# Causal attention of a four-layer kernel: keys widened to 8 head slots, score products on 64x64 array tiles

## The chip, the cores and the metric

One launch runs on the 8 NeuronCores of one Trainium2 chip. Each core takes 16 of the 128 sequences (8 tiles of 128 rows, two sequences of 64 tokens to a tile) and the cores exchange nothing. The metric is the device time in microseconds (us) of the slowest core; the median of several runs counts.

## The reference

Four residual layers over `x` (128 sequences, 64 tokens, 128 features): causal cross attention with 16 heads of 8, a mixture of 8 experts with the best 2 per token, a perceiver attention with 16 heads of 64, and a feed-forward layer with ternary weights. The change touches the first:

```python
qh, kh, vh = (proj(q, wq, bq), proj(k, wk, bk), proj(v, wv, bv))     # 16 heads of 8
score = jnp.einsum('bhtd,bhsd->bhts', qh, kh) / jnp.sqrt(jnp.float32(n_d))
causal = jnp.tril(jnp.ones((T, T), bool))
score = jnp.where(causal, score, -jnp.inf)
attn = jax.nn.softmax(score, axis=-1)
out = jnp.einsum('bhts,bhsd->bhtd', attn, vh)
...
x = x + jnp.tanh(g_xattn[0]) * _L0_xattn_ref(_layernorm(x, axis=-1), ctx_1024, ctx_1024, ...)
```

## The kernel before

Everything is written by hand: each engine has one program, the order in it is the order of execution, and semaphores join the engines. `causal_attention` is a software pipeline over steps s = 0 to 15; an item with lag k treats tile t = s - k. There are 8 tiles, numbered 0 to 7, and most buffers have two turns (`b = t % 2`).

The way of one tile t:

- Lag 0. DVE takes the layer norm's sums (L338, L370, L372); GpSimd (POOL) makes `rstd` with a power (L444); DVE writes `z` (L404).
- Lag 1. PE turns `z` and the context rows (L581, L583), ACT copies them (L487, L488), PE makes the key, query and value projections (L612, L613, L617), and ACT copies them out as `kT` (L501), `qT` (L505) and `v_wide` (L508). In `kT` the 128 partitions are 16 heads times 8 features, and the columns are the 128 key rows of the tile, 64 of each sequence.
- Lag 2. POOL widens the keys (L432): `k_wide` has one slot of 128 columns for each of the 16 heads, in which all other heads' partitions are zero (`kT` times `head_mask`).
- Lag 3. PE makes the scores. PSUM bank `ps_s[g]` holds 8 heads times 64 keys, rows are the queries. First a 128x128 product lays down the causal mask (L531, bf16, 512 columns), then for each sequence q a product adds the scores (L535): the stationary operand is `qT` of that sequence (all 128 partitions, 64 columns), the moving one 8 slots of `k_wide` times that sequence's 64 keys (512 columns, f32); it writes 64 PSUM rows. Bank 0 is finished and signalled before bank 1 is begun; before the mask of bank g PE waits until DVE has read that bank for the tile ahead (`below_done`). DVE takes the maximum (L346, `peak`) and the difference (L350, `below`) of each bank.
- Lag 3 also: ACT takes the exponential (L495). In steps 3 to 12 DVE writes the low half of one part of the later layers' weights (L299, `w_l`), ACT the high half (L294).
- Lag 4. PE turns the weights of the softmax (L564), ACT copies them (L473), PE multiplies with the values (L598), DVE divides by the sums (L389, L394). Lag 5: PE turns `o` (L546), ACT copies it (L466), PE makes the output product (L587, L588), DVE adds it to `xres` (L361) and takes the next layer norm's sums. Lags 6 to 8: `r_z` (L413), its turn (L573), ACT's copies (L480, L481), POOL's low half (L439), the routing logits (L555, L382).

Within a step PE's order is: scores (lag 3), turn of `o`, logits, turn of the probabilities (lag 4), turn of `r_z`, turn of `z`, output product, value product, projections. DVE's is: sums of x, peak and below (lag 3), `w_l`, `xres`, sums, logits, `o`, `z`, `r_z`. POOL's is: `k_wide` (lag 2), `z_rows`, `rstd` (lag 0), `r_rstd` (lag 5); so `k_wide` of tile t - 1 comes right behind `rstd` of tile t + 1.

After the last step DVE routes the tokens (from L711), POOL gathers the experts' rows (L823), and the experts, the perceiver and the ternary layer follow.

Of the kernel before, what the change touches and what calls it, by code (L numbers as in the profile page):

```python
# [16 lines left out]
P = 128  # L17
CORES = 8
B, S, D = 128, 64, 128
NT = B * S // P // CORES  # L20
UN = 4
EPS = 1e-5
H0, D0 = 16, 8
E, I = 8, 512
H1, D1 = 16, 64
INNER = H1 * D1
# [25 lines left out]
ALU = mybir.AluOpType  # L52
# [29 lines left out]
def setup(m, a, bank):  # L82

    ident = m.sb("ident", [P, P])
    ident_b = m.sb("ident_b", [P, P], BF16)
    causal = m.sb("causal", [P, S], BF16)
    head_mask = m.sb("head_mask", [P, H0])
    half_pow = m.sb("half_pow", [P, 16])
    ones_row = m.sb("ones_row", [1, P])
    gate_cols = m.sb("gate_cols", [P, 4])  # L90
    tanhs = m.sb("tanhs", [P, 4])
    before = m.sb("before", [P, P], BF16)
    ones_b = m.sb("ones_b", [P, P], BF16)
    first_key = m.sb("first_key", [P, E])
    multiples = m.sb("multiples", [P, E])
    in_front = m.sb("in_front", [P, E, E])

    count = m.sb("count", [P, P])
    count_round = m.sb("count_round", [P, NB])
    row_no = m.sb("row_no", [P, 1])  # L100
    filled, picked, gates_in, tanhs_done, counted, counts_copied = (
        m.sem(n) for n in ("filled", "picked", "gates_in", "tanhs_done", "counted", "counts_copied"))

    def count_tensor(pe):

        all_ready(pe)
        pe.matmul(bank[:, 0:P], ones_b[:], before[:], start=True, stop=True)
        pe.matmul(bank[:, P:P + 1], before[:], ones_b[:, 0:1], start=True, stop=True).then_inc(counted, 1)

    def count_vector(dve):  # L110
        dve.wait_ge(counted, 1)
        dve.tensor_copy(count[:], bank[:, 0:P]).then_inc(counts_copied, 1)
        dve.tensor_scalar(count_round[:], bank[:, 0:NB], ROUND, None, ALU.add).then_inc(counts_copied, 1)
        dve.tensor_copy(row_no[:], bank[:, P:P + 1]).then_inc(counts_copied, 1)

    def gpsimd(pool):
        pool.memset(half_pow[:], -0.5).then_inc(filled, 1)
        pool.memset(ident[:], 0.0).then_inc(filled, 1)
        pool.wait_ge(filled, 2)
        pool.affine_select(out=ident[:], in_=ident[:], compare_op=ALU.not_equal, fill=1.0,  # L120
                           base=0, pattern=[[-1, P]], channel_multiplier=1).then_inc(picked, 1)
        pool.memset(head_mask[:], 1.0).then_inc(filled, 1)
        pool.memset(ident_b[:], 0.0).then_inc(filled, 1)
        pool.memset(causal[:], 0.0).then_inc(filled, 1)
        pool.wait_ge(filled, 5)
        pool.affine_select(out=ident_b[:], in_=ident_b[:], compare_op=ALU.not_equal, fill=1.0,
                           base=0, pattern=[[-1, P]], channel_multiplier=1).then_inc(picked, 1)

        for h in range(2):
            c = causal[h * S:(h + 1) * S, :]  # L130

            pool.wait_ge(picked, 2 + h)
            pool.affine_select(out=c, in_=c, compare_op=ALU.is_ge, fill=FAR, base=0,
                               pattern=[[-1, S]], channel_multiplier=1).then_inc(picked, 1)

        pool.wait_ge(picked, 4)
        pool.affine_select(out=head_mask[:], in_=head_mask[:], compare_op=ALU.is_ge, fill=0.0,
                           base=0, pattern=[[-D0, H0]], channel_multiplier=1).then_inc(picked, 1)
        pool.wait_ge(picked, 5)
        pool.affine_select(out=head_mask[:], in_=head_mask[:], compare_op=ALU.is_ge, fill=0.0,  # L140
                           base=D0 - 1, pattern=[[D0, H0]], channel_multiplier=-1).then_inc(picked, 1)
        pool.memset(ones_row[:], 1.0).then_inc(filled, 1)

    def routing_constants(pool):
        pool.memset(before[:], 1.0).then_inc(filled, 1)
        pool.memset(ones_b[:], 1.0).then_inc(filled, 1)
        pool.memset(in_front[:], 1.0).then_inc(filled, 1)
        for e in range(E):
            pool.memset(first_key[:, e:e + 1], float(E - e)).then_inc(filled, 1)
            pool.memset(multiples[:, e:e + 1], float(P * e)).then_inc(filled, 1)  # L150
        pool.wait_ge(filled, ALL_FILLED)

        pool.affine_select(out=before[:], in_=before[:], compare_op=ALU.is_gt, fill=0.0,
                           base=0, pattern=[[1, P]], channel_multiplier=-1).then_inc(picked, 1)
        pool.affine_select(out=in_front[:], in_=in_front[:], compare_op=ALU.is_gt, fill=0.0,
                           base=0, pattern=[[1, E], [-1, E]], channel_multiplier=0).then_inc(picked, 1)

    ALL_FILLED, BASIC, ALL_PICKED = 9 + 2 * E, 6, 8

    def load(act):  # L160
        act.dma_start(gate_cols[:], a["gates"].rearrange("(a n) -> a n", a=1).partition_broadcast(P)).then_inc(gates_in, 16)

    def scalar(act):
        act.wait_ge(gates_in, 16)
        act.activation(tanhs[:], gate_cols[:], ACT.Tanh).then_inc(tanhs_done, 1)

    def basic_ready(eng):

        eng.wait_ge(filled, BASIC)
        eng.wait_ge(picked, BASIC)  # L170

    def all_ready(eng):

        eng.wait_ge(filled, ALL_FILLED)
        eng.wait_ge(picked, ALL_PICKED)

    stage = Stage()
    stage.ident, stage.ident_b, stage.causal, stage.head_mask, stage.half_pow = ident, ident_b, causal, head_mask, half_pow
    stage.ones_row, stage.tanhs, stage.before, stage.ones_b, stage.first_key = ones_row, tanhs, before, ones_b, first_key
    stage.multiples, stage.in_front, stage.tanhs_done = multiples, in_front, tanhs_done  # L180
    stage.gpsimd, stage.load, stage.scalar, stage.basic_ready = gpsimd, load, scalar, basic_ready
    stage.all_ready, stage.routing_constants = all_ready, routing_constants
    stage.count, stage.count_round, stage.row_no, stage.counts_copied = count, count_round, row_no, counts_copied
    stage.count_tensor, stage.count_vector = count_tensor, count_vector
    return stage


def causal_attention(m, banks, c, a, xres, ctx_rows, context_mv, context_rstd, z_rows, z_out, logits, w_h, w_l):
# [18 lines left out]
    cT = m.sb("cT", [P, 2, 2, 2, S])  # L207
    qT = m.sb("qT", [P, UN, P])
    kT = m.sb("kT", [P, 2, P])
    k_wide = m.sb("k_wide", [P, 2, H0, P])  # L210

    v_wide = m.sb("v_wide", [P, UN, 2, H0 // 2, 2 * D0 + 2])
    peak = m.sb("peak", [P, 2, H0])
# [4 lines left out]
    o = m.sb("o", [P, 2, D])  # L218
# [11 lines left out]
    ps_s, ps_pT = banks[4:6], banks[6:8]  # L230
# [193 lines left out]
    def gpsimd(pool):  # L424
        for s in range(NT + LAGS):
            if live(s, 2):

                t, b = s - 2, s % 2
                pool.wait_ge(qk_copied, 2 * (t + 1))
                if t >= 2:  # L430
                    pool.wait_ge(scores_done, 2 * (t - 1))
                pool.tensor_tensor(  # L432
                    k_wide[:, b], kT[:, b:b + 1, :].broadcast_to([P, H0, P]),
                    c.head_mask[:].rearrange("p (h o) -> p h o", o=1).broadcast_to([P, H0, P]),
                    ALU.mult).then_inc(k_widened, 1)
            if live(s, 7):
                t, kt = s - 7, (s - 7) % UN
# [3 lines left out]
            if live(s, 0):  # L441
                t, b = s, s % 2
                pool.wait_ge(norm_steps, 3 * (t + 1))
                pool.tensor_tensor(rstd[:, b, :], var_eps[:, b, :], c.half_pow[:, 0:1], ALU.pow).then_inc(rstd_done, 1)  # L444
            if live(s, 5):
                t, b, kt = s - 5, (s - 5) % 2, (s - 5) % UN
# [67 lines left out]
    def tensor(pe):  # L514
        c.basic_ready(pe)
        for s in range(NT + LAGS):
# [6 lines left out]
            if live(s, 3):  # L523

                t, b, kt = s - 3, (s - 3) % 2, (s - 3) % UN
                pe.wait_ge(k_widened, t + 1)
                pe.wait_ge(qk_copied, 2 * (t + 1))
                for g in range(2):
                    if t >= 1:
                        pe.wait_ge(below_done, 2 * t - 1 + g)  # L530
                    pe.matmul(ps_s[g][:], c.ident_b[:],  # L531
                              c.causal[:].rearrange("p (o n) -> p o n", o=1).broadcast_to([P, 8, S]),
                              start=True, stop=True, skip_group_check=True)
                    for q in range(2):
                        mm = pe.matmul(ps_s[g][q * S:(q + 1) * S, :], qT[:, kt, q * S:(q + 1) * S],  # L535
                                       k_wide[:, b, 8 * g:8 * g + 8, q * S:(q + 1) * S],
                                       start=False, stop=True, skip_group_check=True)
                    mm.then_inc(scores_done, 1)
            if live(s, 5):
                t, b = s - 5, (s - 5) % 2  # L540
                pe.wait_ge(o_done, t + 1)
# [5 lines left out]
            if live(s, 8):  # L547
                t, kt = s - 8, s % UN
# [7 lines left out]
            if live(s, 4):  # L556
                t, b = s - 4, s % 2
# [1226 lines left out]
```

## Time and profile before

| | |
|---|---|
| median of 3 runs | 416.84 us (415.09 to 418.25) |
| the profiled execution, its own time | 417.95 us |
| span of its slowest core (core 2), first to last instruction | 416.1 us |
| spans of the other cores | 410.8 to 414.2 us |
| mean granted TensorE clock of core 2 | 0.901 |
| busy on core 2: PE, DVE, ACT, POOL | 326.7, 297.8, 258.5, 203.7 us |
| attention stage on core 2 | from the start to 90.7 us |

The profile shows the slowest core, core 2. Between the span and the execution's own time lie 1.85 us. Times in the trace are counted from the first instruction. An instruction's line is a line of the kernel. PE is the matmul engine, PEld its weight loads, POOL is GpSimd. The granted clock is the share of TensorE's full 2.4 GHz; in a stretch at 0.50 it runs at 1.2 GHz.

### The profile page before, as it was taken

The numbers are of one execution on the slowest core, as the hardware profiler recorded it, in microseconds if no ns is written. First come the engines' busy times: TensorE is split into PE (matmuls) and PEld (weight loads), VectorE is DVE, ScalarE is ACT, GpSimd is POOL, SyncE is SP. The second block draws the span as 40 slices with busy tenths as digits, with TensorE's granted clock in tenths as the row PEclk, the third lists the DMA queues.
The fourth block names the chain that finished last, engine by engine and source line by source line (L and its number), as shares of the span: only waits on it lengthen the run. The fifth ranks groups of instructions, "written<-read, shape, count | busy, mean of one in ns | idle before, by whom it ended". The sixth has DMA issues, their size and how long they took to land.

```text
span 416.1 us, 8327 instructions; the slowest of 8 cores (410.8 to 416.1 us)
## 1 busy us (share of the span) xinstructions
PE 326.7 (79%) x2701; PEld 225.0 (54%) x2735; DVE 297.8 (72%) x696; ACT 258.5 (62%) x676; POOL 203.7 (49%) x225
## 2 busy tenths in 40 slices
PE   1869989840389999805779999999999999989652
PEld 1445555730257777602446667666676776756531
DVE  3499988779549777624577776778888887775564
ACT  1346765551346666303689897897979798876332
POOL 4733775244533432045756565766667555430230
PEclk9997999755599999965899999999999999999885
DMA  6311322355212134100000000000000000000000
GB/s 179 137 49 49 97 55 88 96 133 187 27 38 53 52 53 39 33 25 8 13 0 15 2 13 2 14 1 16 2 8 13 2 8 1 2 8 3 6 6 21
DMA packets 12224, 16.16 MB, mean 39 GB/s; under 512 B 1955, under 2 KB 9254, under 8 KB 12182
## 3 DMA queue, kind: packets, MB, share of 16 engines
q1 hardware_dynamic: 9718, 12.53, 10.1%
q0 software_dynamic: 1248, 2.56, 3.8%
q10 hardware_dynamic: 1216, 0.53, 0.5%
q8 instruction: 24, 0.39, 0.4%
q14 instruction: 18, 0.15, 0.1%
HBM read 13.05 MB, written 2.56 MB: 38 GB/s over the span
## 4 chain that ended last, share of the span: by engine, by line
PE 47%; ACT 16%; issue 12%; DVE 12%; POOL 9%; DMA 3%; ACTq 0%; another core or an unknown queue 0%; POOLq 0%; DVEq 0%
PE bank L1284 4%; ACT probs L1100 4%; POOL perceiver_rnorm L1062 4%; PE bank L843 4%; PE bank L844 4%; PE bank L1321 4%; PE bank L845 3%; ACT perceiver_q_diag L1085 3%; PE bank L535 3%; PE bank L871 2%; PE bank L1242 2%; PE bank L1211 2%; PE bank L1222 2%; POOL attention_k_wide L432 2%; ACT perceiver_squares L1111 2%
## 5 line engine op out<-in xcount | busy, mean ns | idle before, releaser
L1062 POOL TENSOR_TENSOR perceiver_rnorm<-perceiver_square_sums,half_pow 128x8 f32<-128x8 f32 x48 | 82.9, 1736 | 42.7 <-DVE perceiver_square_sums L1205 42.3
L1205 DVE TENSOR_REDUCE perceiver_square_sums<-perceiver_squares 128x8 f32<-128x512 f32 x48 | 31.5, 681 | 32.8 <-ACT perceiver_squares L1111 29.0
L1100 ACT ACTIVATE probs<-bank,perceiver_neg_peak 128x128 f32<-128x128 f32 x128 | 45.4, 372 | 0.4
L823 POOL DMA_INDIRECT experts_rows_blk<-z_out,row_of x23 | 22.2, 964 | 38.4 <-PE bank L853 26.0
L1321 PE MATMUL bank<-perceiver_kT,perceiver_q_diag 128*128 128x128 f32 x256 | 35.4, 281 | 3.9 <-ACT probs L1100 3.3
L1184 DVE SCALAR_TENSOR_TENSOR perceiver_qk_n<-perceiver_rnorm,bank 128x512 f32<-128x512 f32 x48 | 31.8, 680 | 8.4 <-POOL perceiver_rnorm L1062 8.4
L1111 ACT ACTIVATE perceiver_squares<-bank 128x512 f32<-128x512 f32 x48 | 27.7, 617 | 14.3 <-PE bank L1212 14.3
L1211 PE MATMUL bank<-w_l,perceiver_z_h 128*128 128x512 bf16 x80 | 31.6, 395 | 4.4 <-POOL perceiver_z_l L1056 2.6
L1321 PEld LDWEIGHTS bank<-perceiver_kT,perceiver_q_diag 128*128 128x128 f32 x256 | 31.1, 191 | 7.1 <-issue 6.3
L432 POOL TENSOR_TENSOR attention_k_wide<-attention_kT,head_mask 128x2048 f32<-128x2048 f32 x8 | 28.9, 3610 | 3.8 <-ACT attention_qT L505 3.7
L1212 PE MATMUL bank<-w_h,perceiver_z_l 128*128 128x512 bf16 x77 | 30.5, 396 | 0.0
L1085 ACT ACTIVATE perceiver_q_diag<-bank,perceiver_qk_gain 64x512 f32<-64x512 f32 x32 | 21.8, 682 | 13.3 <-PE bank L1242 12.8
L1100 ACT ACTIVATION_READ_ACCUMULATOR probs<-bank,perceiver_neg_peak 128x1 f32 x128 | 26.8, 210 | 0.0
L1044 POOL DMA_INDIRECT perceiver_expert_y<-sorted_y,slot x16 | 15.9, 992 | 22.0 <-DMA sorted_y<-experts_rows_blk 18.4
L915 DVE TENSOR_TENSOR experts_hid<-experts_gate,bank 128x512 f32<-128x512 f32 x23 | 16.8, 732 | 12.2 <-ACT experts_gate L900 7.6
L1222 PE MATMUL bank<-ident,perceiver_qk_n 128*128 128x128 f32 x128 | 21.2, 289 | 5.4 <-ACT perceiver_q_diag L1085 5.4
L1136 DVE TENSOR_REDUCE perceiver_neg_peak<-bank 128x4 f32<-128x512 f32 x32 | 21.8, 682 | 4.9 <-PE bank L1323 4.9
L1263 PEld LDWEIGHTS bank<-probsT,perceiver_v 128*64 128x64 f32 x512 | 17.5, 137 | 13.6 <-issue 12.7
L1210 PE MATMUL bank<-w_h,perceiver_z_h 128*128 128x512 bf16 x61 | 24.2, 396 | 0.3 <-issue 0.2
L1145 DVE TENSOR_TENSOR probs_n<-probs,perceiver_rsum 128x512 f32<-128x512 f32 x32 | 22.9, 716 | 1.1
L1117 ACT COPY probsT<-bank 128x512 f32<-128x512 f32 x32 | 19.5, 609 | 6.4 <-PE bank L1309 6.2
L1263 PE MATMUL bank<-probsT,perceiver_v 128*64 128x64 f32 x512 | 22.0, 228 | 0.7 <-ACT probsT L1117 0.7
(250 smaller groups left out, 908.8 us busy)
## 6 DMA issues: line engine op xcount, KB each, us to landing
attention_raw<-split_w SPq DMA_DIRECT2D x16, 480.0 KB, 3.7
sorted_y<-experts_rows_blk SPq DMA_DIRECT2D x23, 64.0 KB
ternary_raw<-tern_w SPq DMA_DIRECT2D x1, 768.0 KB, 5.2
z_out<-z_rows SPq DMA_DIRECT2D x8, 64.0 KB, 2.5
perceiver_w_out<-perc_out SPq DMA_DIRECT2D x1, 512.0 KB
out<-xres SPq DMA_DIRECT2D x8, 64.0 KB, 1.5
experts_rows_blk<-z_out,row_of POOLq DMA_INDIRECT x23
ctx_rows<-ctx ACTq DMA_DIRECT2D x1, 320.0 KB, 6.3
```

The costliest lines, as they stand in the source:

```text
L432: pool.tensor_tensor(k_wide[:, b], kT[:, b:b + 1, :].broadcast_to([P, H0, P]), c.head_mask[:].rearrange("p (h o) -> p h o", o=1).broadcast ...
L1062: pool.tensor_tensor(rnorm[:, b], square_sums[:, b], c.half_pow[:, 0:8], ALU.pow).then_inc(rnorm_done, 1)
L1085: act.activation(q_diag[r, hb, :, :, h * S:(h + 1) * S], ps_t[r, :].rearrange("p (u q n) -> p u q n", u=4, q=2), ACT.Identity, scale=qk_ga ...
L1100: act.activation(probs[:, b, u], ps_s[:, u * P:(u + 1) * P], ACT.Exp, bias=neg_peak[:, b, u:u + 1], accum_out=sums[:, b, u:u + 1]).then_in ...
L1111: act.square(squares[:, b], ps_kq[b][:]).then_inc(squared, 1)
L1184: dve.scalar_tensor_tensor(qk_n[:, b].rearrange("p (h d) -> p h d", d=D1), rnorm[:, b].rearrange("p (h o) -> p h o", o=1).broadcast_to([P, ...
L1205: dve.reduce_sum(square_sums[:, b], squares[:, b].rearrange("p (h d) -> p h d", d=D1), AX.X).then_inc(reduced, 1)
L1211: pe.matmul(out, s_h, w_l[:, cols], start=False, stop=False)
L1212: return pe.matmul(out, s_l, w_h[:, cols], start=False, stop=True)
L1222: mm = pe.transpose(ps_t[:, u * P:(u + 1) * P], qk_n[:, 1 + g % 2, u * P:(u + 1) * P], c.ident[:])
L1263: mm = pe.matmul(ps_o[h * D1:(h + 1) * D1, u * S:(u + 1) * S], v[:, g % 4, u * P + h * D1:u * P + (h + 1) * D1], probsT[:, b, u, h * S:(h ...
L1321: pe.matmul(ps_s[:, u * P:(u + 1) * P], q_diag[:, hb, u, q], kT[:, b, u], start=u == 0, stop=False, skip_group_check=True)
```

## The change

`k_wide` gets 8 slots instead of 16. Slot j now holds head j in partitions 0 to 63 and head 8 + j in partitions 64 to 127, so `head_mask` has 8 columns and is built in two halves of 64 partitions (four selections on POOL instead of two; PE's first wait and the later count of selections grow by two). The score products contract 64 partitions instead of 128: heads 0 to 7 (g = 0) use the upper half of the array's rows, heads 8 to 15 the lower, and each goes to its own bank as before. Both masks are laid down first; then come the four products in the order (q 0, g 0), (q 0, g 1), (q 1, g 0), (q 1, g 1); each writes 512 columns of 64 PSUM rows. Bank 0 is signalled behind the third product, bank 1 behind the fourth. The number of products, their columns, and everything else stay.

```diff
-    head_mask = m.sb("head_mask", [P, H0])
+    head_mask = m.sb("head_mask", [P, HG])
...
+        for g in range(2):
+            half = head_mask[g * S:(g + 1) * S, :]
+            pool.wait_ge(picked, 4 + 2 * g)
+            pool.affine_select(out=half, in_=half, compare_op=ALU.is_ge, fill=0.0,
+                               base=0, pattern=[[-D0, HG]], channel_multiplier=1).then_inc(picked, 1)
+            pool.wait_ge(picked, 5 + 2 * g)
+            pool.affine_select(out=half, in_=half, compare_op=ALU.is_ge, fill=0.0,
+                               base=D0 - 1, pattern=[[D0, HG]], channel_multiplier=-1).then_inc(picked, 1)
+        pool.wait_ge(picked, MASKED)
...
-    k_wide = m.sb("k_wide", [P, 2, H0, P])
+    k_wide = m.sb("k_wide", [P, 2, HG, P])
...
                 pool.tensor_tensor(
-                    k_wide[:, b], kT[:, b:b + 1, :].broadcast_to([P, H0, P]),
-                    c.head_mask[:].rearrange("p (h o) -> p h o", o=1).broadcast_to([P, H0, P]),
+                    k_wide[:, b], kT[:, b:b + 1, :].broadcast_to([P, HG, P]),
+                    c.head_mask[:].rearrange("p (h o) -> p h o", o=1).broadcast_to([P, HG, P]),
                     ALU.mult).then_inc(k_widened, 1)
...
                     pe.matmul(ps_s[g][:], c.ident_b[:],
                               c.causal[:].rearrange("p (o n) -> p o n", o=1).broadcast_to([P, 8, S]),
                               start=True, stop=True, skip_group_check=True)
-                    for q in range(2):
-                        mm = pe.matmul(ps_s[g][q * S:(q + 1) * S, :], qT[:, kt, q * S:(q + 1) * S],
-                                       k_wide[:, b, 8 * g:8 * g + 8, q * S:(q + 1) * S],
+                for q in range(2):
+                    for g in range(2):
+                        rows = slice(g * S, (g + 1) * S)
+                        mm = pe.matmul(ps_s[g][q * S:(q + 1) * S, :], qT[rows, kt, q * S:(q + 1) * S],
+                                       k_wide[rows, b, :, q * S:(q + 1) * S],
                                        start=False, stop=True, skip_group_check=True)
-                    mm.then_inc(scores_done, 1)
+                        if q == 1:
+                            mm.then_inc(scores_done, 1)
```

## Rows read from the trace of the kernel before

**Rows 1.** Windows of core 2: length, busy us (instructions) of PE, PEld, DVE, ACT, POOL, PEclk, DMA share, GB/s.
```profile
28.00:36.00 8.00, 7.24 (x50) 4.11 (x52) 7.69 (x12) 3.62 (x8) 3.65 (x3) 0.60 0.22 63
36.00:44.00 8.00, 8.00 (x73) 4.62 (x69) 7.76 (x19) 4.89 (x12) 3.07 (x4) 0.97 0.20 64
```

**Rows 2.** Chain that ended last, 12 to 25 us: start us, us, what.
```profile
12.46 3.61 POOL attention_k_wide L432
...
16.58 3.57 POOL attention_k_wide L432
```

**Rows 3.** Timeline of DVE: start us, us, line, operation, count, idle before it and releaser.
```profile
10.23 0.35 DVE L404 TENSOR_SCALAR attention_z<-xres,attention_mean_var,attention_rstd 128x128 f32<-128x128 f32 x1 [0.67 <-POOL attention_rstd L444]
...
16.61 3.62 DVE L404 TENSOR_SCALAR attention_z<-xres,attention_mean_var,attention_rstd 128x128 f32<-128x128 f32 x1 [3.45 <-POOL attention_rstd L444]
...
20.36 0.67 DVE L346 TENSOR_REDUCE attention_peak<-bank 128x8 f32<-128x512 f32 x1
...
28.82 0.67 DVE L346 TENSOR_REDUCE attention_peak<-bank 128x8 f32<-128x512 f32 x1
...
37.29 0.67 DVE L346 TENSOR_REDUCE attention_peak<-bank 128x8 f32<-128x512 f32 x1
...
39.92 1.15 DVE L299 TENSOR_TENSOR w_l<-attention_raw,w_h 128x960 bf16<-128x960 f32 x1
...
43.07 0.67 DVE L346 TENSOR_REDUCE attention_peak<-bank 128x8 f32<-128x512 f32 x1
...
45.71 1.96 DVE L299 TENSOR_TENSOR w_l<-attention_raw,w_h 128x960 bf16<-128x960 f32 x1
...
49.92 0.67 DVE L346 TENSOR_REDUCE attention_peak<-bank 128x8 f32<-128x512 f32 x1
...
56.93 0.69 DVE L346 TENSOR_REDUCE attention_peak<-bank 128x8 f32<-128x512 f32 x1 [0.51 <-PE bank L535]
...
65.30 0.69 DVE L346 TENSOR_REDUCE attention_peak<-bank 128x8 f32<-128x512 f32 x1 [1.38 <-PE bank L535]
```

**Rows 4.** Timeline of POOL, same columns.
```profile
5.21 0.57 POOL L444 TENSOR_TENSOR attention_rstd<-attention_var_eps,half_pow 128x1 f32<-128x1 f32 x1 [1.48 <-DVE attention_var_eps L372]
...
25.01 3.61 POOL L432 TENSOR_TENSOR attention_k_wide<-attention_kT,head_mask 128x2048 f32<-128x2048 f32 x1
...
43.04 3.61 POOL L432 TENSOR_TENSOR attention_k_wide<-attention_kT,head_mask 128x2048 f32<-128x2048 f32 x1
```

**Rows 5.** POOL's groups by line and form: count, busy us, mean ns, idle before.
```profile
L299 POOL TENSOR_TENSOR w_l<-attention_raw,w_h 128x960 bf16<-128x960 f32 x3 | 5.9, 2005 | 0.0
```

**Rows 6.** Timeline of PE, columns as in DVE's.
```profile
16.13 0.61 PE L531 MATMUL bank<-causal,ident_b 128*128 128x512 bf16 x1 [0.45 <-POOL attention_k_wide L432]
16.67 1.98 PE L535 MATMUL bank<-attention_k_wide,attention_qT 128*64 128x512 f32 x4
18.58 0.61 PE L531 MATMUL bank<-causal,ident_b 128*128 128x512 bf16 x1
...
40.97 0.38 PE L531 MATMUL bank<-causal,ident_b 128*128 128x512 bf16 x1
41.27 1.08 PE L535 MATMUL bank<-attention_k_wide,attention_qT 128*64 128x512 f32 x4
42.29 0.39 PE L531 MATMUL bank<-causal,ident_b 128*128 128x512 bf16 x1
...
43.62 0.33 PE L546 MATMUL bank<-ident,attention_o 128*128 128x128 f32 x1
...
47.64 0.38 PE L531 MATMUL bank<-causal,ident_b 128*128 128x512 bf16 x1
...
52.48 0.30 PE L581 MATMUL bank<-ident,attention_z 128*128 128x128 f32 x1 [0.88 <-ACT attention_r_zT L480]
```

**Rows 7.** The chain of waits, as in the second group, at 47 us.
```profile
47.13 0.22 PE bank L613 x2
```

**Rows 8.** A window of core 5, columns as in the first group.
```profile
60.00:68.00 8.00, 6.83 (x63) 5.09 (x63) 5.07 (x14) 4.28 (x13) 3.59 (x4) 0.81 0.21 63
```

More of the change, by code:

```diff
@@ L23 @@
 H0, D0 = 16, 8
+HG = H0 // 2
 E, I = 8, 512
@@ L134, in gpsimd @@
                                pattern=[[-1, S]], channel_multiplier=1).then_inc(picked, 1)
[L136 to L141, printed above, removed]
+        for g in range(2):
[7 more added lines that the diff above has]
+        pool.wait_ge(picked, MASKED)
         pool.memset(ones_row[:], 1.0).then_inc(filled, 1)
@@ L156, in routing_constants @@
                            base=0, pattern=[[1, E], [-1, E]], channel_multiplier=0).then_inc(picked, 1)
-    ALL_FILLED, BASIC, ALL_PICKED = 9 + 2 * E, 6, 8
+    ALL_FILLED, BASIC, MASKED, ALL_PICKED = 9 + 2 * E, 6, 8, 10
     def load(act):
@@ L169, in basic_ready @@
         eng.wait_ge(filled, BASIC)
-        eng.wait_ge(picked, BASIC)
+        eng.wait_ge(picked, MASKED)
     def all_ready(eng):
```

## The prediction, made before the changed kernel ran

> **What bounds the kernel now.** I first read the table of windows to see which engine is full in the attention stage, the only one that the change touches (it ends at 90.7 us on core 2). From 36 to 44 us PE is busy for all 8.00 us and DVE for 7.76; from 28 to 36 us DVE has 7.69, PE 7.24 at a granted clock of 0.60 [rows 1]. So two engines are nearly full there, and shortening one alone would soon meet the other. Which one ends last is read step by step: the chain of waits for the start, then the timelines of DVE, POOL and PE.
>
> *Steps 2 to 4, DVE behind POOL.* In the chain the first `k_wide` stands from 12.46 us, and a second one from 16.58 [rows 2]. In DVE's timeline the `z` of 10.23 us takes 0.35 us, but that of 16.61 takes 3.62, and it ends when the `k_wide` beside it ends [rows 2, 3]. It has the same shape, so for 3.3 us it did not compute: DVE stood while POOL worked. It happens three times in all, in steps 2, 3 and 4 (the `k_wide` of step 3's, at 25.01 us, is among the rows [rows 4]). That they meet follows from the order of POOL: `rstd` of tile t + 1 and then at once `k_wide` of tile t - 1, while DVE waits for that `rstd`. Later `r_rstd` stands between the two, and `z` comes first. The maxima of tiles 0, 1 and 2 start at 20.36, 28.82 and 37.29 us, 8.5 us apart, and wait for nothing but their own engine [rows 3].
>
> *Steps 5 to 8, PE and DVE together.* From the mask at 40.97 us to the next tile's at 47.64 are 6.67 us, all of it PE work [rows 6]. DVE's steps (43.07 to 49.92) take 6.85 us; in them `w_l` takes 1.96 us at 45.71, against 1.15 at 39.92, because the `k_wide` of 43.04 runs until 46.65 [rows 3, 4]. Then PE ends last: the maxima of 56.93 and 65.30 us wait for the scores, 0.51 and 1.38 us, and PE itself idles 0.88 us at 52.48 for a copy of ACT [rows 3, 6].
>
> **The change, part by part.**
>
> *`k_wide` with 1024 columns for 2048.* 3.61 us now [rows 4]. Half of it is 1.81; from the line through POOL's 960 columns in 2.005 us [rows 5] and 2048 in 3.61, 1024 cost 2.10. I take 1.9, nearer to the half, as the 960-column form writes another type. Each `k_wide` is 1.7 us shorter (1.5 to 1.8).
>
> *Score products.* One bank's mask and pair of products take 1.32 us at the full clock (40.97 to 42.29), two banks 2.65 (to 43.62); of each 1.32, the mask has 0.30 and the pair 1.02 [rows 6]. That a pair already runs side by side is read so: an f32 product of 128 columns takes 0.22 us of PE [rows 7], so one of 512 takes about 0.88, and two in turn 1.76, while the pair takes 1.02. Afterwards the four products lie on four different quarters of the array and the two halves of rows write different banks. If all four run side by side, a tile takes two masks and one such turn: at most 0.30 + 0.32 + 1.02 = 1.64, so 1.0 us less. In the cold start a bank takes 2.45 (16.13 to 18.58), its mask 0.54 [rows 6]: 0.54 + 2.45 = 2.99 for a tile, where 4.9 would be due now. No row shows products on two halves of rows; the ends are nothing saved, or 1.0, and below nothing (second rival). I take 1.0, since the two halves of columns do overlap.
> The Trainium skill (TensorEngine Tiling (Array Packing), Theoretical Speedup) gives up to 2x for a dimension of at most 64; the pair here, 1.02 against 1.76, bears that out for columns, and by the same rule for rows the products of a tile would fall from 2.04 to 1.02.
>
> *Waits that come with it.* Bank 0 is now signalled at the end of the four products. DVE gets its first bank 0.3 us later after the scores begin (1.64 against 1.32), and the second 1 us earlier, which is worth nothing as DVE is then busy with the first. Also no product starts before DVE has read both banks of the tile ahead; behind that wait stand all of PE's later items of the step. The cover: `w_l`, which follows the last `below`, starts at 39.92 us, and the next scores only at 40.97 [rows 3, 6], so 1.0 us is spare there. If it is gone, one bank's reading by DVE, about 1.4 us, would stand open, on PE's path.
>
> *Head mask.* Two more selections on POOL, some 0.3 us each. POOL idles 1.48 us before its first `rstd` at 5.21 us [rows 4], which waits for the input; they cost nothing. Without that cover it would be 0.6 us once.
>
> *The sum, by the start of each tile's maximum on DVE* (now 20.36, 28.82, 37.29, 43.07, 49.92, 56.93, 65.30 [rows 3]).
> Tile 0: `k_wide` ends at 12.46 + 1.9 = 14.36. PE idled 0.45 us for it before 16.13 [rows 6], so it can start at 15.68, and the scores end near 15.68 + 2.99 = 18.67: 1.65 earlier. The `z` beside it is released at about 15 us, before the second `k_wide` can begin, and loses nothing.
> Tile 1: `z` of tile 3 still meets a `k_wide`, 1.7 shorter: 3.35 earlier. Tile 2: the same with `z` of tile 4: 5.05 earlier (32.2 us).
> Tile 3: PE's items between two scores stay as they are, and it has its scores at 37.9 to 38.1: 5.0 earlier.
> Tile 4: DVE needs 6.85 - 0.81 (the `w_l` no longer held) = 6.04, PE 6.67 - 1.0 = 5.67, so DVE is late: 5.8 earlier.
> Tiles 5 and 6: PE is late here. The maximum of 56.93 follows its scores' first mask by the 1.4 us of a bank, so that mask is at 55.5, 7.9 after 47.64; the next maximum that waits, at 65.30, is 8.4 later. These steps of PE (the idle for ACT included, which stays) take 6.9 and 7.4 then. Following PE's masks from 36.2 (tile 3) over 41.9, 48.7 and 56.1, plus 1.64, gives 50.4 and 57.8: 6.5 and 7.5 earlier.
> Tile 7: one more `w_l` beside a `k_wide` is freed of its hold, at most the 0.81 of above; I take 0.3. Sum 7.8 us.
>
> From the last maximum to the end nothing is changed. Weight parts are fetched as buffers come free, and routing, experts and the later layers start on data, so they move up together. What comes off is the clock: PE's step has slack in it where it had none, and its granted clock already falls in this stretch on other cores: core 5 has 0.81 from 60 to 68 us [rows 8], which is 3 us at the lower level, 1.5 us of work lost. I take one such fall more, 1.3 us. The gain is 6.5 us: 417.95 - 6.5 = 411.45 for the profiled execution, which lies 1.1 us above the median of 416.84, so **410.3 us** as a median.
>
> **The rivals.**
> *First, the halves of rows do not run side by side* but two pairs follow each other. Then a tile takes 0.30 + 0.32 + 2.04 = 2.66, as now, and DVE gets its first bank 1.3 us later than now. Tile 0 gains nothing (15.68 + 0.54 + 2.45 + 1.9 is 20.6), the two `z` give 3.4, PE's steps nothing, and the last hop takes 1.3 back: 2.1 to 2.5 us, 414.5. For it: no row with two halves of rows. Against it: the overlap of the halves of columns.
> *Second, and on the other side, three turns for four products.* The products now change the half of rows first. If only the halves of rows exclude each other and PE keeps its order, (q 0, g 1) waits for (q 0, g 0), (q 1, g 0) runs beside it, and (q 1, g 1) waits again: 3 x 1.02 + 0.62 = 3.7 a tile, 1.0 more than now. Tile 0 is 2 us later, the `z` give 3.4 back, five steps in which PE is late cost 5, the last hop about 1: 4.5 us slower, 421.3. It decides wherever PE ends last, from tile 3 on.
> *Third, the clock.* If TensorE ran at 1.2 GHz for half of the time from 37 to 65 us, PE's work would be some 40% longer there: PE needs 7.3 us a step on the average after the change, so 4 x 2.9 = 11.7, less the 7.8 won: 3.9 slower, 420.7. Against it: at the lower level a step of PE holds no gaps, and after such a stretch the clock rose in the rows (0.60 in 28 to 36 us, then 0.97 [rows 1]).
> The Trainium skill (TensorE: Matmul & The Clock Gate, The HAM clock gate) says that the throttled state is the default and that activity releases it; the rows of 28 to 44 us agree, and by that rule the change, which makes PE less busy, would give this rival's 420.7.
>
> **How the numbers follow.** The forecast, 407.5 to 412.5, has 0.66: 7.8 without any loss to the clock, down to a `k_wide` of 2.1 us and two falls. More than that (other cores, whose `z` comes free more often) 0.06. First rival 0.16, second 0.06, third 0.06. The range takes in the forecast, the greater gain down to 406 and the first rival up to 415.5. About 1% of 416.84, 4.2 us, is what a measurement can tell from no change: under 412.7 lie the forecast and the greater gain, less a little at the edge, 0.69; between 412.7 and 421 the first rival, that edge and half of the second and third, 0.25; above 0.06.
>
> **What the profile after would show.** `k_wide` in 1.8 to 2.1 us. The `z` of steps 3 and 4 in as much, that of step 2 in 0.35. Four products of a tile within 1.1 us from first start to the next operation, behind two masks 0.2 to 0.3 apart. No `w_l` of DVE over 1.3 us. Routing begins near 84 us instead of 90.7, and from there to the end the time is as now. The prediction is wrong if the four products take 2 us or more, if the masks wait for `below`, if the granted clock is low through most of 37 to 60 us, or if the stages behind attention do not start earlier with it.

## The result, and the profile after

The changed kernel takes 410.65 us (median of 4 runs, 410.14 to 411.49) against 415.96 us for the kernel before (4 runs): ratio 0.9853, 95% interval 0.982 to 0.9886. Timed again beside the later experiments it had 0.9865 (0.9826 to 0.9904). The ratios are taken over the runs in the faster of two states that executions here show, the medians over all runs, so the two need not agree exactly. The forecast was 410.3, made from 416.84 for the kernel before; against the 415.96 of this comparison the gain is 5.3 us where 6.5 was forecast. The profiled execution took 410.5 us, the slowest core's span is 407.7 us, and that is core 0 now. Core 2, which was the slowest before, needs 404.9.

The spans of three cores after:

```profile
core 0: 407.7 us, clock 0.898
...
core 2: 404.9 us, clock 0.910
...
core 5: 404.6 us, clock 0.910
```

DVE's timeline on core 0, with `z` now on L408, `peak` on L350, `w_l` on L303 and the first routing instruction on L718. It answers to [rows 3]:

```profile
16.73 0.35 DVE L408 TENSOR_SCALAR attention_z<-xres,attention_mean_var,attention_rstd 128x128 f32<-128x128 f32 x1 [1.74 <-POOL attention_rstd L448]
20.34 0.69 DVE L350 TENSOR_REDUCE attention_peak<-bank 128x8 f32<-128x512 f32 x1 [3.07 <-PE bank L541]
...
25.09 1.91 DVE L408 TENSOR_SCALAR attention_z<-xres,attention_mean_var,attention_rstd 128x128 f32<-128x128 f32 x1 [0.31 <-POOL attention_rstd L448]
27.13 0.67 DVE L350 TENSOR_REDUCE attention_peak<-bank 128x8 f32<-128x512 f32 x1
...
33.93 0.67 DVE L350 TENSOR_REDUCE attention_peak<-bank 128x8 f32<-128x512 f32 x1
...
39.84 0.69 DVE L350 TENSOR_REDUCE attention_peak<-bank 128x8 f32<-128x512 f32 x1
...
42.50 1.15 DVE L303 TENSOR_TENSOR w_l<-attention_raw,w_h 128x960 bf16<-128x960 f32 x1
...
52.35 0.69 DVE L350 TENSOR_REDUCE attention_peak<-bank 128x8 f32<-128x512 f32 x1 [0.52 <-PE bank L541]
...
60.01 0.69 DVE L350 TENSOR_REDUCE attention_peak<-bank 128x8 f32<-128x512 f32 x1 [1.61 <-PE bank L541]
...
84.91 0.22 DVE L718 TENSOR_REDUCE routing_top<-logits 128x8 f32<-128x64 f32 x1
```

POOL's `k_wide` beside the `z` of 25.09 us, to be held against [rows 4], and PE's scores of tile 0 and tile 3, against [rows 6]:

```profile
25.02 1.90 POOL L436 TENSOR_TENSOR attention_k_wide<-attention_kT,head_mask 128x1024 f32<-128x1024 f32 x1
```

```profile
17.36 1.01 PE L535 MATMUL bank<-causal,ident_b 128*128 128x512 bf16 x2
18.31 1.99 PE L541 MATMUL bank<-attention_k_wide,attention_qT 64*64 64x512 f32 x8
20.23 0.47 PE L588 MATMUL bank<-ident,attention_z 128*128 128x128 f32 x1
...
38.18 0.59 PE L535 MATMUL bank<-causal,ident_b 128*128 128x512 bf16 x2
38.70 1.09 PE L541 MATMUL bank<-attention_k_wide,attention_qT 64*64 64x512 f32 x8
39.72 0.33 PE L553 MATMUL bank<-ident,attention_o 128*128 128x128 f32 x1
```

Read them so. `k_wide` takes 1.90 us for 3.61. The `z` of step 2 is free (0.35 us for 3.62), those of steps 3 and 4 are still held, for 1.91 us. A tile's masks and four products take 1.54 us at the full clock (38.18 to 39.72) where two banks took 2.65, and 2.87 in the cold start; the eight records of the four products lie within 1.09 us, so all four quarters of the array work side by side. The `w_l` that took 1.96 us takes 1.15.

Core 0's input came later: its first `k_wide` stands at 14.29 us, against 12.46 on core 2 before. Counted from there, tile 0's to tile 7's maximum come 1.85, 3.5, 5.2, 5.1, 5.9, 6.4, 7.1 and 7.4 us earlier than on core 2 before, and routing 7.65. The span fell by 8.4: these 7.65, less 1.83 for the later start, plus 2.6 because core 2 had 325.4 us from routing to the end and core 0 has 322.8.

### The profile page after: what moved, and what is told of

Read it like the earlier page. It is cut to its first block, busy times and chain, and to the rows that moved or that the text cites. A ratio compares the mean times of both kernels' runs of the same rounds, so it can differ in the third digit from the quotient of the medians.

```text
span 407.7 us, 8363 instructions; the slowest of 8 cores (404.5 to 407.7 us)
## 1 busy us (share of the span) xinstructions
PE 321.5 (79%) x2735; PEld 224.0 (55%) x2735; DVE 289.6 (71%) x696; ACT 258.7 (63%) x676; POOL 188.8 (46%) x227
## 4 chain that ended last, share of the span: by engine, by line
PE 48%; ACT 16%; DVE 12%; issue 12%; POOL 7%; DMA 3%; ACTq 0%; POOLq 0%; DVEq 0%
PE bank L1291 4%; PE bank L850 4%; ACT probs L1107 4%; PE bank L851 4%; POOL perceiver_rnorm L1069 4%; PE bank L852 4%; PE bank L1328 4%; ACT perceiver_q_diag L1092 3%; PE bank L878 2%; PE bank L1249 2%; PE bank L1229 2%; ACT perceiver_squares L1118 2%; PE bank L1217 2%; PE bank L1219 2%; PE bank L1218 2%
## 5 line engine op out<-in xcount | busy, mean ns | idle before, releaser
L1217 PE MATMUL bank<-w_h,perceiver_z_h 128*128 128x512 bf16 x80 | 31.7, 396 | 2.2 <-POOL perceiver_z_l L1063 2.2
L1219 PE MATMUL bank<-w_h,perceiver_z_l 128*128 128x512 bf16 x80 | 31.5, 393 | 0.0
L1107 ACT ACTIVATION_READ_ACCUMULATOR probs<-bank,perceiver_neg_peak 128x1 f32 x128 | 26.8, 210 | 0.0
L1051 POOL DMA_INDIRECT perceiver_expert_y<-sorted_y,slot x16 | 15.9, 992 | 22.0 <-DMA sorted_y<-experts_rows_blk 18.4
L1270 PEld LDWEIGHTS bank<-probsT,perceiver_v 128*64 128x64 f32 x512 | 17.8, 139 | 13.7 <-issue 12.9
L1102 ACT COPY perceiver_v<-bank 128x512 f32<-128x512 f32 x32 | 18.8, 587 | 3.9 <-PE bank L1219 3.5
```

The source lines that it names most:

```text
L1107: act.activation(probs[:, b, u], ps_s[:, u * P:(u + 1) * P], ACT.Exp, bias=neg_peak[:, b, u:u + 1], accum_out=sums[:, b, u:u + 1]).then_in ...
L1217: pe.matmul(out, s_h, w_h[:, cols], start=True, stop=False)
L1219: return pe.matmul(out, s_l, w_h[:, cols], start=False, stop=True)
L1270: mm = pe.matmul(ps_o[h * D1:(h + 1) * D1, u * S:(u + 1) * S], v[:, g % 4, u * P + h * D1:u * P + (h + 1) * D1], probsT[:, b, u, h * S:(h ...
```

## The experiments

All times are compared with the kernel before, run beside them. The last three columns are medians over the 8 cores of one profiled execution, in us: from the first `k_wide` to tile 7's maximum, from there to the first routing instruction, and both together (the stage). Each is a median by itself, so the first two need not add up to the third.

| kernel | ratio (95% interval) | median, before | to tile 7 | behind it | stage |
|---|---|---|---|---|---|
| before | | 416.6 | 60.8 | 16.5 | 77.7 |
| changed | 0.9853 (0.982 to 0.9886) | 410.65, 415.96 | 51.3 | 19.3 | 70.7 |
| keys alone | 1.0352 (1.0291 to 1.0412) | 433.37, 416.63 | 63.6 | 16.4 | 80.0 |
| products alone | 1.0026 (1.000 to 1.0052) | 418.07, 416.63 | 58.4 | 18.7 | 76.7 |
| order by bank | not compared | 411.74 (one run) | 51.8 | 19.3 | 70.7 |
| changed, `z` first | 0.9795 (0.9751 to 0.984) | 408.80, 416.63 | 49.6 | 19.1 | 68.2 |
| before, `z` first | 0.9867 (0.982 to 0.9914) | 411.76, 417.87 | 55.0 | 16.6 | 71.7 |
| same half of rows | 1.0181 (1.0127 to 1.0234) | 424.64, 417.87 | 54.8 | 17.8 | 73.4 |
| keys alone, all rows | 0.9857 (0.9816 to 0.9897) | 411.39, 417.87 | 54.5 | 16.5 | 71.4 |
| `z` and `r_z` first | 0.9805 (0.9763 to 0.9847) | 409.15, 417.87 | 49.1 | 20.3 | 69.0 |
| changed, fillers | 0.9753 (0.9713 to 0.9794) | 406.48, 416.92 | 51.3 | 15.3 | 66.7 |
| changed, `z` first, fillers | 0.9719 (0.9664 to 0.9774) | 404.56, 416.92 | 49.4 | 15.3 | 64.7 |
| changed, again | 0.9865 (0.9826 to 0.9904) | 411.62, 416.92 | 52.4 | 18.6 | 70.6 |
| before, `z` first, fillers | 0.987 (0.9845 to 0.9895) | 410.97, 416.66 | 55.5 | 16.2 | 71.7 |

**Keys alone.** Each bank keeps its mask and its pair together:

```diff
                 for g in range(2):
                     ...mask of bank g...
+                    rows = slice(g * S, (g + 1) * S)
+                    for q in range(2):
+                        mm = pe.matmul(ps_s[g][q * S:(q + 1) * S, :], qT[rows, kt, ...], k_wide[rows, b, :, ...], ...)
+                    mm.then_inc(scores_done, 1)
```

> The keys have 8 slots, but each bank's mask and its two products stay together, bank 0 ahead of bank 1, so that no two halves of rows can overlap. Theory (two engines nearly full, each term only counts where its engine ends last): the holds of z fall from 3.6 to 1.9 us, the maxima of tiles 0 to 2 come 2 to 4.5 us earlier, but from tile 3 on PE's step of 6.7 us ends last and the stage from the first k_wide to the first routing instruction is 2.5 to 3.5 us shorter than before (about 7.7 in the changed kernel on undisturbed cores); time about 413. Rival (the keys are the whole of it, PE has slack): 6 us or more shorter, time as in the changed kernel, near 410.

Both missed: it is 3.5% slower than before, and `z` is not held at all (0.35 us in steps 1 to 7 on every core, where 1.9 was expected). PE's timeline on core 2 says why:

```profile
34.94 1.97 PE L540 MATMUL bank<-attention_k_wide,attention_qT 64*64 64x512 f32 x4
...
45.23 1.08 PE L540 MATMUL bank<-attention_k_wide,attention_qT 64*64 64x512 f32 x4
```

The same pair takes 1.97 us at 35 us and 1.08 at 45. TensorE ran at 1.2 GHz until 42.7 us here, until 41.4 to 42.7 on four cores and until 24.6 to 26.8 on the other four. On the changed kernel the full clock came at 16.9 to 22.4 us. PE was hardly idle in that time (busy 7.37 to 8.00 us of each 8 us window from 12 to 52 us on this core). On core 0 the low level came back at 58.5 us and stayed to 133.6, which made that core's stage 96.8 us. The two cores that were least touched have stages of 73.6 us, 4.1 us shorter than the median of before, where 2.5 to 3.5 was expected.

**Products alone.** `k_wide` and `head_mask` keep 16 slots, of which the products read 8:

```diff
-    k_wide = m.sb("k_wide", [P, 2, HG, P])
+    k_wide = m.sb("k_wide", [P, 2, H0, P])
...
-                                       k_wide[rows, b, :, q * S:(q + 1) * S],
+                                       k_wide[rows, b, 0:HG, q * S:(q + 1) * S],
```

> Products as in the changed kernel, but POOL still writes 16 slots (8 of them unused), so k_wide takes 3.6 us. Theory: the z of steps 2 to 4 are held 3.6 us as before, so nothing is won up to tile 3; PE's shorter step wins 1 to 2 us at tiles 5 and 6; the stage is 1 to 2.5 us shorter than before, time about 414.5. With the keys alone that makes some 4.5 us where both together gave 7.7, so the two need each other. Rival (the products are the whole of it): 5 us or more shorter.

The size missed. At tile 7's maximum 2.4 us are won, though 1.3 of them already at tile 2, where the theory had nothing: the `z` of step 4 is free on five of the eight cores. Behind that maximum 2.2 us are lost again, and the time is that of before. The rival falls. What is lost there is the subject of the fillers, below.

**Order by bank.** The loops over g and q are exchanged.

> The changed kernel with the four products in the order bank 0 (q 0, q 1), bank 1 (q 0, q 1). Theory (all four quarters of the array run side by side): a tile's scores still take 1.55 us of PE at the full clock and the stage is as in the changed kernel, within 0.5 us. Rival (the order matters, because halves of rows or of columns exclude each other in part): the four products take 1.5 to 3 us instead of 1.0.

The theory holds, on the one run there is. On core 2:

```profile
40.97 0.59 PE L535 MATMUL bank<-causal,ident_b 128*128 128x512 bf16 x2
41.50 1.09 PE L541 MATMUL bank<-attention_k_wide,attention_qT 64*64 64x512 f32 x8
```

**`z` first,** on the changed kernel and then on the kernel before:

```diff
                     pool.wait_ge(scores_done, 2 * (t - 1))
+                pool.wait_ge(z_done, min(s, NT))
                 pool.tensor_tensor(k_wide[:, b], ...)
```

> The changed kernel, and POOL waits for z of the tile two ahead before it widens the keys, so that DVE is no longer held in steps 3 and 4. Theory (the hold of DVE is on the path where it is left): z takes 0.35 us in all steps; tile 1's maximum comes 1.5 us earlier, tile 2's 1.5 to 3, and since PE ends last behind that some 1.2 to 1.6 us are kept; time about 409.3. Rival (PE ends last already in steps 3 and 4): no change from the changed kernel, 410.6.

Right, and a little more: 0.9795. No `z` of steps 1 to 7 takes over 0.35 us, on any core, and tile 1's and 2's maxima come 1.5 and 2.9 us earlier than in the changed kernel.

> The kernel before, with 16 slots and the old products, and POOL waits for z of the tile two ahead before it widens the keys. Theory (of the long k_wide, the hold of DVE is what costs): z takes 0.35 us in steps 2 to 4, tile 1's maximum comes 4 to 5 us earlier; PE's step of 6.7 us then ends last, and 2 to 4 us are kept, if TensorE's clock rises as early as before; time 413 to 415. Rival (k_wide's own length is on the path to the scores): no change, or slower by the 0.4 us that k_wide waits in each step, 417 to 418.

More than expected: one wait on the old kernel gives 0.9867, as much as the whole change. Two of its `z` and a `w_l` on core 3 (the lines of the old kernel, `rstd` one line further):

```profile
16.07 0.34 DVE L404 TENSOR_SCALAR attention_z<-xres,attention_mean_var,attention_rstd 128x128 f32<-128x128 f32 x1 [3.45 <-POOL attention_rstd L445]
...
24.03 0.35 DVE L404 TENSOR_SCALAR attention_z<-xres,attention_mean_var,attention_rstd 128x128 f32<-128x128 f32 x1 [0.32 <-POOL attention_rstd L445]
...
35.05 1.43 DVE L299 TENSOR_TENSOR w_l<-attention_raw,w_h 128x960 bf16<-128x960 f32 x1
```

`k_wide` still takes 3.61 us there, and `w_l` now pays for meeting it: this one takes 1.43 us, and on core 2 five in a row take 2.04, 2.04, 2.39, 1.78 and 1.43 for the usual 1.15. That is 3.9 us of hold, where core 2 had 11.7 in the kernel before (three `z` and four `w_l`). So it was mainly not POOL's own time that stood on the path but DVE's hold. One thing else went with the hold: in the kernel before, TensorE falls to 1.2 GHz for 3.4 to 6.9 us between 28 and 45 us on all eight cores, here on none, in the changed kernel on core 0 alone (on two cores when it was run again). Core 0 there reaches tile 7's maximum 0.4 us later than the cores that kept the full clock, so this fall seems to cost little; its share in the gain was not separated.

**Same half of rows.** `rows = slice(0, S)` for both banks.

> The changed kernel, but both banks' products use partitions 0 to 63 (so heads 8 to 15 get the scores of heads 0 to 7): two pairs follow each other, each on one half of the rows. Theory after the keys-alone run (pairs on half of the rows leave TensorE at 1.2 GHz longer): the four products take 2 us at the full clock and 3.8 at the lower one, the full clock comes after 25 us on most cores, and the time is 420 to 435. Rival (only the turns cost, as in the prediction's first rival): 414 to 416, the full clock from 17 to 22 us as in the changed kernel.

The median fits the theory, but the seven runs reach from 417.62 to 427.33 us, and the clock fits only in part: the full clock came at 12 to 17 us on six cores and at 27 on two. So half-filled rows alone do not hold the start at the lower level. The four products take 1.94 us at the full clock (two pairs in turn), here on core 5:

```profile
41.35 0.59 PE L535 MATMUL bank<-causal,ident_b 128*128 128x512 bf16 x2
41.88 1.94 PE L541 MATMUL bank<-attention_k_wide,attention_qT 64*64 64x512 f32 x8
```

Six cores have stages of 71.7 to 73.6 us, hardly more than the changed kernel; the slowest, core 4, lost the full clock at 47 us and kept the low one to 122. Two of its windows (length, busy us and count of PE, PEld, DVE, ACT, POOL, PEclk, DMA share, GB/s):

```profile
52.00:60.00 8.00, 7.28 (x55) 6.20 (x54) 5.42 (x13) 3.30 (x8) 1.19 (x2) 0.50 0.20 63
60.00:68.00 8.00, 8.00 (x29) 4.27 (x28) 2.68 (x7) 2.88 (x7) 1.90 (x1) 0.50 0.00 0
```

**Keys alone, all rows.**

```diff
-                        mm = pe.matmul(ps_s[g][q * S:(q + 1) * S, :], qT[rows, kt, ...], k_wide[rows, b, :, ...], ...)
+                        mm = pe.matmul(ps_s[g][q * S:(q + 1) * S, :], qT[:, kt, ...], k_wide[:, b, :, ...], ...)
```

> The keys-alone kernel with products over all 128 partitions as before (bank 0 and bank 1 both get the sum of heads j and 8 + j, so the scores are others): POOL's and DVE's work and all orders are those of the keys-alone run, and the products fill all rows again. Theory (the half-filled rows kept the clock low there): full clock from 17 to 28 us, stage 73 to 75 us, time 412 to 414. Rival (the clock is low there because of something else, such as the other order of z and k_wide): as the keys-alone run, above 425.

The theory holds: full clock from 16.3 to 21.6 us on all cores, and 411.39 us for 433.37. The programs are those of keys alone but for the rows, so in that order of masks and pairs it was the half-filled rows that kept the clock low; by what mechanism no run shows. The gain is the changed kernel's, with PE's steps as long as before. On core 1, DVE and then PE's masks:

```profile
31.32 0.67 DVE L350 TENSOR_REDUCE attention_peak<-bank 128x8 f32<-128x512 f32 x1
...
37.10 0.68 DVE L350 TENSOR_REDUCE attention_peak<-bank 128x8 f32<-128x512 f32 x1
...
43.14 0.67 DVE L350 TENSOR_REDUCE attention_peak<-bank 128x8 f32<-128x512 f32 x1
...
50.25 0.69 DVE L350 TENSOR_REDUCE attention_peak<-bank 128x8 f32<-128x512 f32 x1 [1.14 <-PE bank L539]
```

```profile
27.55 0.38 PE L535 MATMUL bank<-causal,ident_b 128*128 128x512 bf16 x1
...
34.29 0.38 PE L535 MATMUL bank<-causal,ident_b 128*128 128x512 bf16 x1
...
40.96 0.38 PE L535 MATMUL bank<-causal,ident_b 128*128 128x512 bf16 x1
```

PE's step is 6.7 us and DVE's 6.0, but PE is ahead: its mask at 27.55 us belongs to the maximum of 31.32, 3.8 us later, where 1.4 would do. It loses 0.6 to 1.0 us of that lead a tile and ends last only from tile 5 on.

**`z` and `r_z` first.** The turn of `r_z` on PE and its copies on ACT move to the start of a step.

> The kernel with z first (changed kernel and POOL waits for z), and PE turns r_z, and ACT copies it, at the start of a step, so that PE no longer waits 0.9 us for ACT in two steps. Theory (PE ends last in those two steps): 1 to 1.8 us faster than with z first alone, 407 to 408. Rival (DVE ends last there by then): no change, 408.8.

No gain, as the rival had it, but not for its reason: at tile 7's maximum it is 0.5 us ahead of `z` first, and behind it 1.2 us are lost, a place that neither theory had.

**Fillers.** While PE waits in the last steps, it repeats the causal mask into a bank that is done with:

```diff
+            for _ in range({11: 10, 12: 3, 13: 5}.get(s, 0)):
+                pe.wait_ge(below_done, 2 * NT)
+                pe.matmul(ps_s[0][:], c.ident_b[:], c.causal[:]...broadcast_to([P, 8, S]), start=True, stop=True, ...)
             if live(s, 5):
                 t, b = s - 5, (s - 5) % 2
                 pe.wait_ge(o_done, t + 1)
```

> The changed kernel, and PE lays down the causal mask again and again (10, 3 and 5 times in steps 11 to 13, into a bank that is read no more) while it waits for o of the last tiles and for the last logits. Theory (of the 9.5 us that the changed kernel has won at tile 7's maximum, 2.7 are given back behind it because TensorE falls to 1.2 GHz 3 to 10 us earlier, counted from that maximum, on most cores): the full clock lasts through the turns and products of tile 7, from tile 7's maximum to routing are 16 to 17.5 us instead of 19.3, the stage takes 68 to 69 us, the time is 408 to 409. Rival (the last steps are longer for another reason, or the clock falls all the same): 19.3 us or more, the time of the changed kernel or up to 2 us above it.

> The same fillers in the kernel with z first. Theory: from tile 7's maximum to routing 16 to 17.5 us instead of 19.1, time 405.5 to 407, the fastest of all. Rival: no faster than z first alone, 408.8 or above.

> The changed kernel as it is, timed beside the two with fillers. Both theories: ratio to the kernel before 0.983 to 0.988, stage 70 to 72 us on most cores, 19 us from tile 7's maximum to routing.

The theory holds, and by more than it asked: 15.3 us behind tile 7's maximum on every core, 406.48 us, and with `z` first 404.56, the fastest of all. PE in the last turn of the probabilities, first on core 4 of the kernel before, then on core 5 of the changed one, then on core 4 with fillers (the row of 67.94 us is the fillers):

```profile
78.64 0.33 PE L546 MATMUL bank<-ident,attention_o 128*128 128x128 f32 x1 [1.09 <-DVE attention_o L394]
...
79.06 1.07 PE L564 MATMUL bank<-ident,attention_probs 128*128 128x128 f32 x8
```

```profile
68.51 0.33 PE L553 MATMUL bank<-ident,attention_o 128*128 128x128 f32 x1 [2.58 <-DVE attention_o L398]
...
69.01 1.95 PE L571 MATMUL bank<-ident,attention_probs 128*128 128x128 f32 x8
```

```profile
67.94 2.33 PE L548 MATMUL bank<-causal,ident_b 128*128 128x512 bf16 x10
70.56 0.33 PE L558 MATMUL bank<-ident,attention_o 128*128 128x128 f32 x1 [0.29 <-DVE attention_o L398]
...
70.99 1.07 PE L576 MATMUL bank<-ident,attention_probs 128*128 128x128 f32 x8
```

The same turn takes 1.07, 1.95 and 1.07 us. In the changed kernel PE stands idle 2.58 us ahead of it, and the clock has fallen to 0.50; the windows of the first two of these cores, in the same order, show it:

```profile
76.00:84.00 8.00, 6.23 (x91) 5.21 (x90) 7.03 (x23) 5.90 (x14) 2.02 (x5) 1.00 0.44 125
```

```profile
68.00:76.00 8.00, 6.80 (x53) 6.16 (x54) 4.89 (x17) 3.00 (x8) 1.49 (x3) 0.55 0.38 118
```

> The kernel before (16 slots, pairs of products) with both additions: POOL waits for z, and PE's fillers in steps 11 to 13. Theory (the change itself is worth about 5.5 us at tile 7's maximum once the hold of DVE and the clock behind it are taken out of the comparison): from the first k_wide to tile 7's maximum 55 us as in the old kernel with z first, 15.3 us from there to routing, stage 70.3, time 409.5 to 411, some 5.5 us above the changed kernel with the same two additions. Rival (with both additions the change is worth nothing): 404 to 406.

It fits the theory: 410.97 us, though the stage is 71.7 us and not 70.3. On the old kernel the fillers change nothing (0.987 for 0.9867). With both additions the change itself, short keys and products together, is worth 410.97 - 404.56 = 6.4 us.

The profiled executions of all kernels go the same way. Of the 55 cores on which PE idles 2.46 to 2.59 us at this place (ahead of tile 7's turn of `o`), all are at the lower level 3.7 to 7.2 us behind tile 7's maximum. Of the 31 with 0.99 to 1.39 us there, 28 keep the full clock to 10.3 us or longer and three do not. Of the 24 with fillers, where at most 0.29 us is left, all keep it to 15.9 us or longer.

## Why the prediction was right, and where it was not

*The parts.* `k_wide` at 1.9 us (1.90), a tile's scores at 1.64 at most and 2.99 in the cold start (1.54 and 2.87), the free `z` of step 2 and the still held ones of steps 3 and 4 (0.35, 1.91, 1.96), `w_l` without its hold (1.15): as predicted. That halves of rows overlap, which no row of before showed, is now seen: eight records within 1.09 us, against 1.94 where both pairs use the same half. The Trainium skill (TensorEngine Tiling (Array Packing), Theoretical Speedup) gives up to 2x for a dimension of at most 64, and the 1.09 for 1.94 agrees. The second rival, three turns, falls with the same 1.09 us and with the order by bank, where nothing changes.

*The sum up to tile 7.* Predicted 1.65, 3.35, 5.05, 5.0, 5.8, 6.5, 7.5, 7.8; seen on the two slowest cores 1.85, 3.5, 5.2, 5.1, 5.9, 6.4, 7.1, 7.4. Over all cores the gain there is 9.5 (60.8 to 51.3): in the kernel before, five of eight cores lost the full clock once or twice more between 53 and 69 us and need 60.4 to 62.8 us, where the other three, core 2 among them, need 58.4 to 60.1. The wait for both banks, named as a risk, cost 0.2 us once, at tile 1, and nothing afterwards.

*The step that failed* is the term for the clock: one fall more in PE's steps, read off core 5's window of 60 to 68 us, 1.3 us. Up to tile 7's maximum the falls became fewer: two cores for five in that last part, and one core for eight between 28 and 45 us. The loss is behind tile 7's maximum, where the prediction held that nothing is changed: the low level begins 3.7 to 7.0 us behind that maximum, while on seven of eight cores it began at 10.6 to 11.2 before, and these last turns take 19.3 us for 16.5. On core 2 they were long already (19.2), so the core the forecast was made from hid it. The fillers show the cause: without the 2.58 us of idle PE the clock stays, and 15.3 us are enough. That the sum came out is luck: 9.5 - 2.8 = 6.7 is near the 7.8 - 1.3 = 6.5 of the forecast, but two terms were off in opposite ways. The rule that was cited there, that activity releases the throttled state (the Trainium skill, TensorE: Matmul & The Clock Gate, The HAM clock gate), agrees with the fillers, 1.95 us for that turn without and 1.07 with them. The 420.7 us drawn from it did not come (410.65), and keys alone goes against it: there PE was busy 7.37 us or more of each 8 us, and the lower level lasted until 42.7 us. (That rival's sum was high, too: at half the clock for half of the time the same work takes a third longer, not 40%.)

*The first rival's price failed too.* Two pairs in turn were to cost PE's whole gain and give 414.5 us. Same half of rows has 417.6 to 427.3 and keys alone 433.4, and mainly not for the turns (the stages of the cores with little of the lower level are within 1 to 3 us of the changed kernel's) but for the clock. And the reading behind that price, that PE ends last from tile 3 on, was wrong for tiles 3 and 4, where PE runs ahead of DVE, as keys alone with all rows shows.

*What the gain is made of.* Each of three edits that free DVE in steps 2 to 4 gives about 1.4%: the change, `z` first on the old kernel, keys alone with all rows. The products on quarters alone give nothing measurable (1.0026), and beside the shorter keys only 0.7 us of the stage, since what they win by tile 7 the clock takes back behind it. Only with that hole filled do they count: keys alone with all rows has a stage of 71.4 us, the changed kernel with fillers 66.7. Some 4.7 us is thus an estimate of the products' share; keys alone with all rows and fillers, which would show it, was not run. The 6.4 us above are the whole change's, short keys included.

## What to carry to other kernels

An operation that shows several times its usual duration and ends when another engine's does is held; freeing it by order (one wait) can be worth as much as halving the other engine's work, so try the order first, and look at which operation meets the long one instead. When an engine is made faster, look at the stretch behind its last full step: new idle time there can cost TensorE its clock, and a few products without use can be cheaper than the low clock. And read the clock term from several cores, since the slowest one may already have paid it.

## What the runs showed of the hardware that was not expected

- Products on half of the array's rows, one pair at a time, kept TensorE at 1.2 GHz until 24.6 to 42.7 us, and the same pairs over all rows until 16.3 to 21.6, in two kernels that differ in nothing else. With both pairs on the same half and both masks ahead of them, the full clock came at 12 to 17 us on six cores and at 27 on two, so the half-filled rows are not all of it. On one core of each of the two kernels with half-filled rows the low level later lasted 75 us (58.5 to 133.6, and 47 to 122). Four quarters side by side show none of that (16.9 to 22.4).
- The windows' PEclk shows 1.00 until the first change of the clock is recorded, though the pairs take 1.97 us there and 1.08 later: before that first record the clock is read from durations.
- In all but two of the fourteen profiled executions, one to four cores began their first `k_wide` about 2 us later (13.7 to 14.7 us, against 11.7 to 12.5 on the others), for DVE's first operation on rows of x, which waits for their DMA, came at 5.2 to 6.3 us instead of 3.6 to 4.4, on kernels with 8 and with 16 slots. As the slowest core counts, it costs up to 2 us of the time; what sets it stays open.
